# Splitting the first expert's w1 inside the dispatch stage of a soft mixture of experts

**Profiler page.** The page is one execution under the profiler, slowest core; times in us unless marked ns, Lnnn a source line. Parts: engine busy times, 40 slices in busy tenths (PEclk is TensorE's granted clock), DMA queues, the critical chain, the costliest instruction groups (busy, mean ns, idle before and its releaser), DMA issues. The chain is left out here.

```text
span 2020.7 us, 40902 instructions
## 1 busy us (share of the span) xinstructions
PE 1881.8 (93%) x13345; PEld 1477.1 (73%) x13345; DVE 1749.1 (87%) x5201; ACT 1453.5 (72%) x3817; POOL 149.7 (7%) x132
## 2 busy tenths in 40 slices
PE   4989889999999999979989796999999999999698
PEld 3877767777777777757878585677777777777477
DVE  6877699999999999967776797999999999999797
ACT  3547378888878888846564785788878888878597
POOL 0003210000000000000030332000000000000032
PEclk9999999999999999989999898999999999999899
DMA  2002100000000000000011230000000000000122
GB/s 70 1 1 62 52 19 4 12 6 7 12 7 6 12 4 9 1 22 1 0 56 40 84 84 27 9 4 12 9 4 12 7 6 12 7 6 1 43 84 84
DMA packets 68938, 45.50 MB, mean 23 GB/s; under 512 B 9280, under 2 KB 61584, under 8 KB 68752
## 3 DMA queue, kind: packets, MB, share of 16 engines
q1 hardware_dynamic: 68752, 43.15, 7.4%
HBM read 32.56 MB, written 2.10 MB: 17 GB/s over the span
## 5 line engine op out<-in xcount | busy, mean ns | idle before, releaser
L523 ACT ACTIVATE a_prob<-a_prob,a_neg_max 128x512 f32<-128x512 f32 (+3 forms) x1024 | 571.6, 562 | 220.2 <-DVE a_neg_max L617 220.2
L617 DVE CUSTOM_DVE_ANT_0 a_prob<-bank,a_rel 128x512 f32<-128x512 f32 (+3 forms) x1024 | 430.4, 486 | 0.1
L438 PE MATMUL bank<-ident,a_prob 128*128 128x128 f32 x2560 | 373.7, 277 | 10.6 <-ACT a_pt L528 4.6
L438 PEld LDWEIGHTS bank<-ident,a_prob 128*128 128x128 f32 x2560 | 290.2, 141 | 95.5 <-ACT a_pt L528 38.5
L646 DVE TENSOR_SCALAR a_prob<-a_prob,a_inv 128x512 f32<-128x512 f32 (+3 forms) x1024 | 314.8, 382 | 4.5
L455 PE MATMUL bank<-a_pt,a_v 128*64 128x512 f32 (+3 forms) x2048 | 304.0, 439 | 0.0
L455 PEld LDWEIGHTS bank<-a_pt,a_v 128*64 128x64 f32 x2048 | 135.9, 137 | 152.6 <-issue 119.1
L528 ACT COPY a_pt<-bank 128x512 f32<-128x512 f32 x384 | 218.4, 569 | 4.0 <-PE bank L438 4.0
L523 ACT ACTIVATION_READ_ACCUMULATOR a_prob<-a_prob,a_neg_max 128x1 f32 x1024 | 198.1, 193 | 0.0
L399 PE MATMUL bank<-a_k_pair,a_q_pair 64*128 64x512 f32 (+3 forms) x1024 | 181.7, 347 | 4.2 <-DVE a_k_pair L633 4.2
L624 DVE COPY a_pt<-bank 128x512 f32<-128x512 f32 x256 | 175.1, 684 | 5.7 <-PE bank L438 5.7
(11 more groups left out here) (301 smaller groups left out, 3731.4 us busy)
## 6 DMA issues: line engine op xcount, KB each, us to landing
t_w<-in_L_ffn_w SPq DMA_DIRECT2D x64, 256.0 KB, 3.3
early<-in_L_ffn_w SPq DMA_DIRECT2D x32, 256.0 KB, 3.0
a_xt_seq<-pair_hi SPq DMA_DIRECT2D x64, 64.0 KB, 1.8
a_xt_seq<-pair_lo SPq DMA_DIRECT2D x64, 64.0 KB, 1.9
x_tokens<-in_L_attn_x SPq DMA_DIRECT2D x4, 512.0 KB, 6.9
out<-x_tokens SPq DMA_DIRECT2D x8, 256.0 KB, 2.4
early<-in_L_attn_w_qkv SPq DMA_DIRECT2D x2, 512.0 KB, 4.6
a_wo<-in_L_attn_w_out SPq DMA_DIRECT2D x2, 512.0 KB, 4.5
```

The lines of the kernel that those rows point to most:

```text
L438: ins = pe.transpose(turn_to[c][:, col:col + P], prob[:, ring, u, src:src + P], ident[:])
L523: nc.scalar.activation(tile, tile, ACT.Exp, bias=neg_max[:, ring, o:o + 1], scale=-1.0, accum_out=total[:, ring, o:o + 1]).then_inc(s_e, 1)
L617: nc.vector.tensor_tensor_reduce(out=prob[:, ring, u, at:at + size], in0=score_at(u, i), in1=rel[:, T - size:T], scale=-slope, scalar=-MAS ...
```

**Old kernel.**

| what | before |
|---|---|
| time, median of 3 (lowest to highest) | 2020.67 us (2020.53 to 2025.0) |
| the profiled execution: time, span | 2022.84 us, 2020.7 us |
| busy in the span: PE, DVE, ACT, POOL | 1881.8, 1749.1, 1453.5, 149.7 us |
| mean granted clock of TensorE | 0.978 |
| first call: dispatch's last VectorE operation ends, ScalarE's first operation behind the barrier starts | 149.40, 150.25 us |
| second call: GpSimd's first cast starts, its first subtraction starts and takes | 1024.75, 1025.68 and 1.58 us |

**Task.**

```python
def _L0_ffn_ref(x, norm_gamma, slot_norm_gamma, slot_embeds, w1, b1, w2, b2):
    xn = rmsnorm(x, norm_gamma)
    sn = rmsnorm(slot_embeds, slot_norm_gamma)
    logits = einsum('bnd,esd->bnes', xn, sn)
    dispatch = softmax(logits, axis=1)
    combine = softmax(logits.reshape(b, n, e * s), axis=-1)
    slots = einsum('bnd,bnes->besd', xn, dispatch)          # dispatch stage
    h = gelu(einsum('besd,edh->besh', slots, w1) + b1)      # expert stage: w1 is split for this
    eo = einsum('besh,ehd->besd', h, w2) + b2
    return einsum('bmd,bnm->bnd', eo.reshape(b, e * s, DIM), combine)

x = x + 0.5 * _L0_ffn_ref(layernorm(x), ...)      # first call
x = x + _L0_attn_ref(layernorm(x), ...)
x = x + 0.5 * _L0_ffn_ref(layernorm(x), ...)      # second call
...                                               # a top-2 mixture, a second attention, a top-2 mixture
```

**Modification.** A pair of buffers for the two halves of the first expert's w1 is allocated ahead of dispatch. GpSimd writes them at the end of its program in dispatch, behind its last copy of z. In the expert stage the pair serves as buffer 0 (experts 0, 2, 4, 6), GpSimd skips expert 0 and counts its two semaphores up by one instead. Matmuls and values stay the same.

```diff
+        w1_first = (sb("w1_hi0", [P, HID], F32R), sb("w1_lo0", [P, HID], F32R))
...
 def dispatch(...):          # GpSimd
                 with pool.Fori(1, B // 2) as i:
                     keep(2 * i, 0)
                     keep(2 * i + 1, 1)
+                pool.wait_ge(s_early, 16 * 4)
+                w1, (hi, lo) = core.early[:, 0, 0], w1_first
+                nc.gpsimd.tensor_copy(hi[:], w1).then_inc(s_w1h, 1)
+                pool.wait_ge(s_w1h, 1)
+                nc.gpsimd.tensor_tensor(lo[:], w1, hi[:].bitcast(F32), ALU.subtract).then_inc(s_w1l, 1)
...
 def slot_experts(...):
-        w1_hi, w1_lo = sb("w1_hi", [P, 2, HID], F32R), sb("w1_lo", [P, 2, HID], F32R)
+        w1_hi, w1_lo = ((first[:], sb(name, [P, HID], F32R)[:])
+                        for first, name in zip(w1_first, ("w1_hi1", "w1_lo1")))
...
                 def step(e, u, work):          # GpSimd
-                    if "F" in work:
+                    if "F" in work and not (isinstance(e, int) and e == 0):
...
+                pool.sem_inc(s_w1h, 1)
+                pool.sem_inc(s_w1l, 1)
                 steps(step, pool.Fori)
...
-                        pe.matmul(hidden[c][:], w1_hi[:, u, cols], hi, start=True, stop=False)
+                        pe.matmul(hidden[c][:], w1_hi[u][:, cols], hi, start=True, stop=False)
```

More of the change, by code:

```diff
@@ L773, in soft_moe @@
         half_inv = sb("half_inv", [P, NT])
+        w1_first = (sb("w1_hi0", [P, HID], F32R), sb("w1_lo0", [P, HID], F32R))
         slots_hi, slots_lo = slots_of_pair(core.pair_hi), slots_of_pair(core.pair_lo)
-        dispatch(core, pre, w, spare, combine_t, slots_hi, slots_lo, half_inv)
+        dispatch(core, pre, w, spare, combine_t, slots_hi, slots_lo, half_inv, w1_first)
         core.end_phase()
         expert_out = sb("expert_out", [P, B, E_SLOT, S_SLOT])
-        slot_experts(core, pre, w, spare, slots_hi, slots_lo, expert_out, core.b1_t, core.b2_t)
+        slot_experts(core, pre, w, spare, slots_hi, slots_lo, expert_out, core.b1_t, core.b2_t, w1_first)
         core.end_phase()
@@ L791, in load_expert, with dispatch @@
                  w["w2"][e].rearrange("(k p) d -> p k d", p=P)).then_inc(done, 16)
-def dispatch(core, pre, w, spare, combine_t, slots_hi, slots_lo, half_inv):
+def dispatch(core, pre, w, spare, combine_t, slots_hi, slots_lo, half_inv, w1_first):
     nc, x, ident, bank = core.nc, core.x, core.ident, core.bank
@@ L832, in dispatch @@
         s_slh, s_slc = sem("slots_hi"), sem("slots_lo")
-        s_seen = sem("z_seen")
+        s_seen, s_w1h, s_w1l = sem("z_seen"), sem("w1_hi"), sem("w1_lo")
         def steps(step, loop):
@@ L1086, in _, with slot_experts @@
                 steps(step, pe.Fori)
-def slot_experts(core, pre, w, spare, slots_hi, slots_lo, expert_out, b1_t, b2_t):
+def slot_experts(core, pre, w, spare, slots_hi, slots_lo, expert_out, b1_t, b2_t, w1_first):
     nc, bank = core.nc, core.bank
@@ L1143, in step @@
                         pool.sem_inc(s_seen, 1)
-                        nc.gpsimd.tensor_copy(w1_hi[:, u], w1[:, u]).then_inc(s_w1h, 1)
+                        nc.gpsimd.tensor_copy(w1_hi[u], w1[:, u]).then_inc(s_w1h, 1)
                         pool.wait_ge(s_w1h, e + 1)
-                        nc.gpsimd.tensor_tensor(w1_lo[:, u], w1[:, u], w1_hi[:, u].bitcast(F32),
+                        nc.gpsimd.tensor_tensor(w1_lo[u], w1[:, u], w1_hi[u].bitcast(F32),
                                                 ALU.subtract).then_inc(s_w1l, 1)
+                pool.sem_inc(s_w1h, 1)
+                pool.sem_inc(s_w1l, 1)
                 steps(step, pool.Fori)
@@ L1161, in first_layer @@
                         cols = slice(P * c, P * c + P)
-                        pe.matmul(hidden[c][:], w1_hi[:, u, cols], hi, start=True, stop=False)
-                        pe.matmul(hidden[c][:], w1_hi[:, u, cols], lo, start=False, stop=False)
-                        pe.matmul(hidden[c][:], w1_lo[:, u, cols], hi, start=False, stop=True).then_inc(s_h, 1)
+                        pe.matmul(hidden[c][:], w1_hi[u][:, cols], hi, start=True, stop=False)
+                        pe.matmul(hidden[c][:], w1_hi[u][:, cols], lo, start=False, stop=False)
+                        pe.matmul(hidden[c][:], w1_lo[u][:, cols], hi, start=False, stop=True).then_inc(s_h, 1)
                 def second_layer(e, u):
```

**Outcome.** Change in run time: -0.2%.

The changed kernel takes 2019.15 us (median of 20 runs, 2015.27 to 2021.13); the kernel before, timed beside it, 2023.05 us (20 runs, 2018.6 to 2025.63). The ratio is 0.998, 95% interval 0.9974 to 0.9986: 4.0 us faster (2.8 to 5.3). The 2020.67 us that the prediction started from were the median of three of those runs.

A forecast was written before the change was run, and what follows sets the result against it. TensorE was taken to bound the expert stage, handing its gain on to the end: 2.45 us from the earlier start + 0.6 from the clock, in two calls 6.1 us, so 2020.67 - 6.1 is about 2014.5 us, range 2010.5 to 2017.8.

The forecast's parts named there:

- TensorE starts at 150.45, 2.45 us earlier: Start of the expert stage: TensorE waits only for the barrier and two semaphore increments, so it starts 2.45 us earlier.
- The clock is at full speed at the start and then falls after some three matmuls: Expert stage start, likelier clock case: some three matmuls run at 394 instead of 628 ns, about 0.6 us per call.
- The sums: First expert's matmuls at 394 instead of 628 ns: three give about 0.6 us; all twelve, without a fall, about 2.3 us.
- In the stage TensorE is the bound: Expert stage: TensorE is busy for all of 10.00 us, so its gain at the start reaches the barrier at the end.
- 2020.67 - 6.1 is about 2014.5 us: Whole kernel: 2.45 + 0.6, about 3.05 us in each of two calls, 6.1 us, taken from 2020.67 us.
- the range: Whole kernel: the predicted time of 2014.5 us was given a range of 2010.5 to 2017.8 us.
- The strongest way to slower: GpSimd's copies hold up VectorE mid-dispatch and the start meets a longer half-clock stretch: about 2022 us; slower had chance 0.03.
- Faster by over 0.3%: Whole kernel: faster by over 0.3% was given chance 0.51, within 0.3% 0.46, slower 0.03.

The follow-up runs named there:

- a second comparison: The changed kernel timed again with no edit, against the kernel before: 2018.86 us (11 runs) against 2020.89 us, ratio 0.9989 (0.998 to 0.9998).

**Why the prediction missed.**

The change makes the kernel faster because TensorE starts the expert stage 2.54 us earlier in each of two calls. It idled 5.07 us over the barrier, waiting for GpSimd's split, and idles 2.54 us now. The expert stages end 2.44 and 2.54 us earlier, 5.0 us in all; the time fell by 4.0 us (2.8 to 5.3). With the split put back at the start of the stage, and the one inside dispatch kept, the kernel took 2022.9 us against 2022.22 us for the kernel before (between 0.8 us faster and 2.8 us slower): no gain is left.

- *TensorE starts at 150.45, 2.45 us earlier.* Right: 150.50, and 2.54 us earlier against VectorE's last operation of dispatch.
- *The clock is at full speed at the start and then falls after some three matmuls; that gives about 0.6 us per call.* Right in size, by luck: in the first call two matmuls ran at the higher clock, in the second none did, but the clock came back earlier (before 155, where it had been about 158). TensorE reached its first second layer 3.3 and 3.1 us earlier, 0.8 and 0.6 more than its start. The sums don't follow from the durations that they name: 3 and 12 times 628 less 394 ns are 0.7 and 2.8 us, and not 0.6 and 2.3. At half clock the matmuls followed each other 0.43 us apart, at full clock 0.23; with these the sums come out at 0.6 and 2.4.
- *In the stage TensorE is the bound, so what it gains is handed on to the barrier at the end.* This is the step that failed. The stretch in which TensorE was busy for 10.00 of 10.00 us, 175 to 185, lies behind the place that mattered. Ahead of it the kernel before has this, TensorE busy for 4.94 of 5.00 us:

```profile
165.00:170.00 5.00, 4.94 (x22) 3.69 (x21) 4.97 (x7) 4.42 (x8) 2.27 (x2) 1.00 0.52 163
```

There TensorE waited for the split of the fourth expert's w1 (expert 3, counted from 0), the end of a chain through other engines: VectorE's split of expert 1's w2, the load into that buffer, GpSimd's split. Beyond the ordinary 0.23 us from matmul to matmul the wait was 0.23 and 0.28 us in the two calls before the change, and 1.16 and 0.83 us after it. TensorE reached the place 3.4 and 3.1 us earlier, the chain ended only 2.47 and 2.54 us earlier, and the stage ended 2.44 and 2.54 us earlier: 5.0 us in all in place of 6.1. With the load of w1 waiting for w1's split alone, that wait vanished, the stage ended another 1.27 and 0.91 us earlier, and the kernel took 2013.72 us against 2022.22. The same edit on the kernel before gave 2020.48 us against 2020.89, nothing that can be told from zero: the chain cost little until the change let TensorE come earlier.
- *2020.67 - 6.1 is about 2014.5 us.* The starting value was the median of three runs and lay 2.4 us under the median of twenty, 2023.05 us. From that one the same sum gives 2017.0 us, inside the range; the measured 2019.15 us lies above it. The range allowed for the size of the gain, and not for the starting value. Of the 4.65 us between forecast and measurement the starting value makes 2.4, what the stage didn't hand on 1.1; the rest, some 1.1 us, lies between the rows of the two expert stages and the time.
- *The strongest way to slower: GpSimd's copies hold up VectorE in dispatch, and the start meets a longer stretch at half clock.* It did not come. TensorE's stretch at half clock got shorter, from about 5 us to under 4, and dispatch with the split inside it was no longer in the profile.
- *Faster by over 0.3% was given the higher chance.* It is faster by 0.20% (0.14 to 0.26), and by 0.11% (0.02 to 0.20) in a second comparison.

What stays open: the rows of the expert stages show 5.0 and, in a second profile, 5.6 us, the timings 4.0 us (2.8 to 5.3) and 2.2 us (0.4 to 4.0). The first call's combine stage has TensorE start some 0.35 us later than before in the kernels with the split inside dispatch, even where the split is done twice, so it doesn't come from the earlier start; why was not tried. The rest was not traced to a place: the kernel before varies by 7 us from run to run, and the part of the program behind these stages took 946.1 us in the profile before, 948.5 and 947.9 us in the two profiles after.

**What to carry to other kernels.**

Before a saved wait is counted to the end of its stage, look for the next chain that meets the engine there (a load, a split, a buffer coming free). Ask how long before the engine's use it ends, and how far its own start moves with the change: these two together are the most that can be handed on. Here the chain ended with no time to spare, and moved up by 2.5 us where the engine moved by 3.1 to 3.4. A load that waits for two buffers' readers where it overwrites one of them makes such a chain. And a forecast in microseconds needs a starting value from more than three runs where runs spread by several.

**What the runs showed of the hardware.**

- An idle stretch of 2.54 us, from the last matmul of dispatch to the first of the experts, didn't keep TensorE's clock: it fell to half just behind the restart in the first call, and the second call's first matmuls ran at half too. With six matmuls added at the end of dispatch it fell ahead of expert 3's first layer behind an idle of only 1.94 us. With these, and the load of w1 no longer waiting for the split of w2, it fell at the start of combine behind one of 1.96 us; with the load changed alone the same 1.96 us left it at 1.00. So the length of the idle by itself doesn't tell.
- Where GpSimd split w1 while VectorE subtracted two operands from SBUF, VectorE took longer, and in one profile GpSimd too. GpSimd's cast of 128x512 took 0.62 us inside dispatch and 1.16 us at 164.16 in the changed kernel, beside such subtractions; four of these took VectorE 2.49 us where GpSimd stood idle and 3.98 us there:

```profile
160.04 2.49 DVE L1238 TENSOR_TENSOR a_w_split<-s_hid,s_hid_hi 128x512 fp32r<-128x512 f32 x4
...
164.17 3.98 DVE L1238 TENSOR_TENSOR a_w_split<-s_hid,s_hid_hi 128x512 fp32r<-128x512 f32 x4
```

The Trainium skill, "SBUF — State Buffer", section "Who interferes with whom", says that a VectorE instruction with two SBUF inputs contends with a GpSimd instruction that reads SBUF; these rows agree. The cast isn't always the one that waits: at the same place it took 0.62 us in a second profile of the changed kernel, with VectorE's four subtractions at 4.00 us. The longer cast lies on the chain to expert 3's w1: it makes a half us of TensorE's wait there in the first call.
